# A first head group made in three copies, a middle chain in the ring of maxima, and local attention by twos

## The chip, the core and the metric

The kernel runs on one core of one Trainium2 chip. A core has five engines with an instruction stream each: TensorE (PE, matmuls into the eight banks of PSUM), VectorE (DVE), ScalarE (ACT), GpSimd (POOL) and SyncE (SP, which here only issues transfers). Each stream runs in order, and engines wait for each other on semaphores. The metric is the device time of one execution in microseconds (us).

## The reference

The input x is 2 batches of 1024 tokens of 128 channels. Four layers follow each other, each of them `x = x + layer(layernorm(x))`; cut to what matters:

```python
def attn_a(x, W, b):                 # 16 heads of 8 channels, causal over all 1024 tokens
    q, k, v = split(einsum('btc,oc->bto', x, W) + b)
    att = where(tril, einsum('bhtd,bhsd->bhts', q, k) / sqrt(8), -inf)
    return einsum('bhts,bhsd->bhtd', softmax(att), v)

def ffn(x, weight_q, weight_scale, bias):   # int8 rows of x times int8 weights
    x_scale = max(max(abs(x), -1), 1e-6) / 127
    x_q = clip(round(x / x_scale), -128, 127)
    return (x_q @ weight_q.T) * x_scale * weight_scale + bias

def attn_b(x, ...):                  # 16 heads of 64 channels
    h = rmsnorm(x) * norm_w
    q, k, v = h @ w_q, h @ w_k, h @ w_v
    idx = top_k(h @ scorer_w + scorer_b, 32)      # 32 picked tokens of each batch
    # each token looks at the earlier ones of its window of 128 and at the earlier picked ones
    attn = softmax(concat(local scores, scores of picked keys))
    return (attn_local @ v + attn_picked @ v[idx]) @ w_out

x = x + attn_a(layernorm(x)); x = x + ffn(layernorm(x))
x = x + attn_b(layernorm(x)); x = x + ffn(layernorm(x))
```

## The kernel before

**Front.** x is loaded batch by batch and normalised on DVE (`first_moments`, `first_rows`), turned by PE (`first_turn`, hT) and multiplied by the weights (`first_product`: two halves of 512 tokens each of q, k and v). The scores must keep f32 precision through bf16 matmuls, so each query and key is split in three bf16 parts (`high`, `middle`, and a last rest: hi, mid, lo). The parts lie in stacks of 72 rows (`qst` and `kst`, three of each), 3 parts x 3 parts x 8 channels, so that one matmul sums all products of parts. A stack holds one group of four heads. SP fills it with 18 transfers of 64 KB (`load_part`, eight rows of 1024 tokens for four heads each).

**Attention a** has eight steps q (2 batches x 4 head groups). Before a step, 22 units of row maxima are found (`maximum`): PE forms the scores and adds the causal mask into one of two ring slots (PSUM banks 0-1 and 2-3), and DVE reduces them (L858, `max_drained`). The 128 x 32 maxima are split in three bf16 parts (`split_maxima`), turned by PE (L1396), copied (`copy_rows`, nT) and sent by SP as three more rows of the query stack (`load_rows`). The step proper is `score` on PE (L1435, into banks from 4 on by `SCORE_BANK`), exp on ACT (L1226), the mask on POOL (L664), `weigh` on PE (L1456) and `gather` through the ring (L1471). The maxima of step q+1 run between the scores of step q.

**The middle chain** f(i) is, for batch i, the linear layer between the attentions and the normalisation, scorer and pick of 32 tokens for attention b. On PE it has the pieces xt (turn of the rounded rows), mu0 and mu1 (the int8-style product), ht0 and ht1 (turn of the normalised rows hn), sc0 and sc1 (scorer), sp, hg, kg, vg0 and vg1 (picked tokens, their keys and values). f(0) runs inside steps q = 4 to 7, all its PE pieces through bank 6; therefore the scores use three banks up to q = 3 and two after it. f(1) runs inside the first local steps.

**Local attention** has 16 steps s of 128 tokens. On PE a step is pg (turn of the probabilities of picked tokens of the step before), p0 to p3 (turn of its local probabilities by four heads), s0 to s2 (scores of this step), g, w0 to w3 (weighing), q0 to v1 (projections, two steps ahead) and `out`. ACT copies each turned piece and makes the exponentials e0a to e2b, DVE adds masks and finds maxima and sums, POOL multiplies the probabilities by the inverse sums (n0 to n2, L777 and L778). The last linear layer runs behind it in five units g(0) to g(4).

**What sets the order.** Each piece has a time in a table (`F_PE`, `B_PE`, `G_PE`, `FIRST_AT`, and so for DVE, ACT and POOL); all pieces of an engine are sorted by these times when the program is written, and stand in its stream in that order. `PSUM` banks are given out along the PE order (`place`, `free`, `taken`). `keep_busy(n)` issues n matmuls of 512 columns whose results nothing uses: 6 at the start, 16 before the first maxima, 2 behind each of the first 22 units, 8 before the first turn of maxima, and 10 before the first score.

Of the kernel before, what the change touches and what calls it, by code (L numbers as in the profile page):

```python
# [5 lines left out]
F32 = mybir.dt.float32  # L6
# [19 lines left out]
MROWS = ROWS + PARTS  # L26
VCOLS = 16
# [40 lines left out]
MAX_START, STEP_START = 36.0, 62.0  # L68
# [35 lines left out]
def max_time(q, k):  # L104

    if q == 0:
        widths = [P * (t + 1) * n for t, _, n in MAX_UNITS]
        return MAX_START + (STEP_START - MAX_START - 1) * sum(widths[:k]) / sum(widths)
# [17 lines left out]
def gather_time(q):  # L126
# [7 lines left out]
F_DVE = [("sa1", 0.0), ("sb1", 1.0), ("rq1", 2.0), ("hi0", 2.6), ("hi1", 3.4), ("lo0", 4.2), ("lo1", 5.0), ("sz", 7.6), ("cl", 12.2),  # L134
         ("rd0", 13.2), ("rd1", 14.2), ("ac00", 19.0), ("ac01", 20.0), ("ac10", 21.0), ("ac11", 22.0),
# [11 lines left out]
def f_time(b, offset):  # L147

    if b == 1:
        return START_B + 8.0 + 1.45 * offset  # L150
    if offset >= TOP:
        return start_a(STEPS_A - 1) + 1.0 + offset - TOP
    return gather_time(GROUPS - 1) + 3.5 + 1.9 * offset
# [3 lines left out]
B_PE = [("pg", 0.0), ("p0", 0.45), ("s0", 1.05), ("g", 2.15), ("p1", 3.3), ("w0", 3.85), ("s1", 4.45), ("p2", 5.55), ("w1", 6.1),  # L157
        ("s2", 6.7), ("p3", 7.5), ("w2", 8.05), ("q0", 8.6), ("w3", 9.6), ("q1", 10.1), ("k0", 10.95), ("k1", 11.95),
        ("v0", 12.95), ("v1", 13.85), ("out", 14.75)]
B_ACT = [("pg", 0.5), ("p0", 1.0), ("e0a", 3.1), ("p1", 3.8), ("e0b", 4.4), ("p2", 6.05), ("e1a", 6.6), ("e1b", 7.6), ("p3", 8.0),  # L160
         ("q0", 9.6), ("o0", 10.2), ("o1", 10.7), ("e2a", 10.9), ("q1", 11.1), ("e2b", 11.4), ("k0", 12.0), ("k1", 13.0),
         ("v0", 13.9), ("v1", 14.8)]
B_DVE = [("s0", 2.05), ("s1", 5.5), ("n0", 7.5), ("s2", 8.7), ("n1", 10.1), ("n2", 12.2), ("out", 16.6)]
B_POOL = [("n0", 8.9), ("n1", 11.5), ("n2", 13.3)]
# [6 lines left out]
G_PE = [("xt", 9.0), ("mu0", 11.5)]  # L171
G_DVE = [("rq", 0.5), ("sz", 3.8), ("zm", 5.2), ("cl", 6.5), ("rd", 7.3), ("ac0", 13.0)]
G_ACT = [("xc", 10.3)]
G_POOL = [("n1", 0.8), ("n2", 1.7), ("n3", 2.6), ("bi", 6.6), ("ad0", 14.5)]
# [31 lines left out]
def f_items(table):  # L206
    return [(f_time(b, offset), "f", name, b) for b in range(BATCH) for name, offset in table]
# [1503 lines left out]
```

## Time and profile before

| what | value |
|---|---|
| time, median of 3 runs | 667.58 us (667.55 to 669.77) |
| profiled execution: time, span | 669.85 us, 668.0 us |
| mean granted TensorE clock of it | 0.955 of full speed |
| PE busy | 594.2 us (89%) |
| DVE busy | 440.6 us (66%) |
| ACT busy | 393.6 us (59%) |
| POOL busy | 253.1 us (38%) |
| first maximum on DVE, first score on PE | at 40.89 us, at 72.76 us |
| first `out` of local attention, the 15th | at 372.04 us, at 643.69 us |

Busy is the time in which an engine has an instruction at work, and the shares are of the span. A granted clock of 1.00 is 2.4 GHz, one of 0.50 is 1.2 GHz; a mean between them is a mix of stretches at either level. The profiled execution is 2.27 us longer than the median of the runs, and the span is 1.85 us shorter than its execution.

### The profile page before, as it was taken

How to read it: one execution, taken by the hardware profiler on the slowest of the kernel's cores; microseconds unless marked ns; L12 is line 12 of the kernel's file. 1: busy time of each engine (PE TensorE's matmuls, PEld its weight loads, DVE VectorE, ACT ScalarE, POOL GpSimd, SP SyncE). 2: the span in 40 equal slices, each digit the busy share in tenths (PEclk: the TensorE clock that was granted, in tenths of full speed). 3: DMA queues.
4: the chain of work that ended last, by engine and by line, in shares of the span. 5: the costliest groups of instructions: out<-in, count | busy, mean ns of one | idle time of the engine just before them, and what ended most of it. 6: DMA issues, size and time to landing. Idle time of an engine off the chain costs nothing.

```text
span 668.0 us, 13359 instructions
## 1 busy us (share of the span) xinstructions
PE 594.2 (89%) x4872; PEld 360.3 (54%) x4872; DVE 440.6 (66%) x1256; ACT 393.6 (59%) x852; POOL 253.1 (38%) x486
## 2 busy tenths in 40 slices
PE   5699899999999897997999979799997989998974
PEld 3353334444443342432547757567776767776763
DVE  6459477877879686856656768369557565455554
ACT  2640366766665574556567656666556756765762
POOL 3150206132233552854021666933335333344341
PEclk9799699999998998979999999999998989998998
DMA  3345103133413040000000000000000000000000
GB/s 91 59 68 79 19 1 57 20 104 109 60 30 45 17 58 2 2 0 2 1 2 1 3 0 2 2 1 1 1 2 0 18 1 17 2 1 17 1 1 17
DMA packets 13686, 15.29 MB, mean 23 GB/s; under 512 B 2574, under 2 KB 8593, under 8 KB 13621
## 3 DMA queue, kind: packets, MB, share of 16 engines
q1 hardware_dynamic: 13351, 14.17, 11.3%
q8 instruction: 39, 0.64, 0.4%
q10 hardware_dynamic: 270, 0.26, 0.3%
q14 instruction: 26, 0.21, 0.1%
HBM read 3.67 MB, written 1.05 MB: 7 GB/s over the span
## 4 chain that ended last, share of the span: by engine, by line
PE 57%; DVE 20%; ACT 8%; POOL 7%; issue 5%; DMA 2%; ACTq 0%; SPq 0%; POOLq 0%; DVEq 0%
PE PS L1456 9%; DVE neg L858 8%; PE PS L1410 7%; PE PS L1435 7%; PE PS L1570 6%; PE PS L1592 4%; PE PS L1607 4%; PE PS L1566 4%; PE PS L1639 3%; PE PS L1648 3%; DVE pr L1048 2%; ACT probs L1226 2%; PE PS L1354 2%; PE PS L1630 2%; POOL z L708 2%
## 5 line engine op out<-in xcount | busy, mean ns | idle before, releaser
L1226 ACT ACTIVATE probs<-PS 128x512 f32<-128x512 f32 (+1 forms) x304 | 160.7, 576 | 120.7 <-PE PS L1435 117.4
L858 DVE TENSOR_REDUCE neg<-PS 128x1 f32<-128x640 f32 (+7 forms) x176 | 172.7, 1026 | 69.3 <-PE PS L1413 68.6
L664 POOL TENSOR_SCALAR_AFFINE_SELECT probs<-probs 128x128 f32<-128x128 f32 (+2 forms) x176 | 60.7, 349 | 164.2 <-ACT probs L1226 160.7
L1435 PE MATMUL PS<-qst,kst 75*128 75x512 bf16 (+3 forms) x384 | 103.0, 340 | 13.5 <-ACT probs L1226 8.9
L1295 ACT ACTIVATE pr<-pr,nmin 128x160 f32<-128x160 f32 x256 | 90.0, 419 | 28.0 <-DVE nmin L1048 28.0
L1410 PE MATMUL PS<-kst,qst 72*128 72x512 bf16 (+3 forms) x384 | 101.7, 342 | 5.3 <-DVE neg L858 3.1
L1048 DVE CUSTOM_DVE_ANT_0 pr<-PS,masks 128x160 f32<-128x160 f32 x256 | 66.0, 319 | 39.7 <-PE PS L1592 39.5
L1456 PE MATMUL PS<-probs,va 128*16 128x512 f32 (+3 forms) x768 | 76.6, 517 | 2.5 <-POOL probs L664 2.5
L1435 PEld LDWEIGHTS PS<-qst,kst 75*128 75x128 bf16 x384 | 32.1, 100 | 60.9 <-ACT probs L1226 33.5
L1060 DVE TENSOR_REDUCE sums<-pr 128x6 f32<-128x960 f32 (+1 forms) x48 | 49.9, 1039 | 22.2 <-ACT pr L1295 21.6
L777 POOL TENSOR_TENSOR prg<-pr,inv 128x192 f32<-128x192 f32 (+1 forms) x45 | 21.7, 482 | 109.8 <-DVE inv L1062 109.6
L1410 PEld LDWEIGHTS PS<-kst,qst 72*128 72x128 bf16 x384 | 34.0, 100 | 51.2 <-DVE neg L858 24.5
L778 POOL TENSOR_TENSOR pr<-pr,inv 128x768 f32<-128x768 f32 (+1 forms) x45 | 59.8, 1329 | 0.0
L1413 PE MATMUL PS<-causal,identb 128*128 128x128 bf16 x256 | 53.9, 225 | 0.0
L1592 PE MATMUL PS<-kT,qT 64*128 64x160 f32 x512 | 48.3, 318 | 0.0
L1570 PE MATMUL PS<-hT,wk 128*128 128x128 f32 x256 | 38.0, 298 | 8.7 <-ACT qT L1282 5.1
L1274 ACT ACTIVATE pT<-PS 128x512 f32<-128x512 f32 x64 | 37.5, 587 | 12.5 <-PE PS L1607 12.3
L1639 PE MATMUL PS<-pT,vw 128*64 128x128 f32 x512 | 42.8, 289 | 1.8 <-ACT pT L1274 1.7
L1607 PE MATMUL PS<-ident,pr 128*128 128x128 f32 x256 | 42.0, 288 | 1.7 <-DVEq L941 1.1
L1592 PEld LDWEIGHTS PS<-kT,qT 64*128 64x128 f32 x512 | 36.7, 188 | 8.6 <-issue 6.4
L1570 PEld LDWEIGHTS PS<-hT,wk 128*128 128x128 f32 x256 | 33.8, 207 | 12.0 <-ACT qT L1282 7.4
L1456 PEld LDWEIGHTS PS<-probs,va 128*16 128x16 f32 x768 | 17.5, 98 | 39.4 <-issue 21.0
(186 smaller groups left out, 859.5 us busy)
## 6 DMA issues: line engine op xcount, KB each, us to landing
qst<-parts SPq DMA_DIRECT2D x72, 64.0 KB
kst<-parts SPq DMA_DIRECT2D x69, 64.0 KB
xs<-in_L_attn_a_x_dram SPq DMA_DIRECT2D x2, 512.0 KB, 5.9
out_dram<-xs SPq DMA_DIRECT2D x3, 256.0 KB, 2.2
qst<-nT SPq DMA_DIRECT2D x32, 6.0 KB
wk<-in_L_attn_b_w_k_dram SPq DMA_DIRECT2D x1, 512.0 KB, 3.7
wv<-in_L_attn_b_w_v_dram SPq DMA_DIRECT2D x1, 512.0 KB, 4.5
wq<-in_L_attn_b_w_q_dram SPq DMA_DIRECT2D x1, 512.0 KB, 5.4
```

The source lines that it names most:

```text
L664: pool.affine_select(out=v, in_=v, compare_op=ALU.is_ge, fill=zero, base=0, pattern=[[0, nh], [1, P]], channel_multiplier=-1).then_inc(mas ...
L858: dve.tensor_reduce(neg[:, q % 2, h0:h0 + nh, t], src, X, ALU.max, negate=True).then_inc(max_drained, 1)
L1048: ins = dve.tensor_tensor_reduce(pr[par][:, h0 + h], PS[:, slot + h % 2, KEYS * (h // 2):KEYS * (h // 2 + 1)], masks[at[0]][:, at[1]], 1.0 ...
L1226: act.activation(probs[:, at % PROB_SLOTS, 0:nh * wide], PS[:, SCORE_BANK[q, u], 0:nh * wide], ACT.Exp).then_inc(exped, 1)
L1295: ins = act.activation(pr[par][:, h], pr[par][:, h], ACT.Exp, bias=nmin[:, par, h:h + 1], scale=-1.0)
L1410: mm = pe.matmul(PS[:, bank, at:at + ws], qst[i][0:ROWS, h, P * t:P * (t + 1)], kst[i][0:ROWS, h, s0:s0 + ws], start=True, stop=not last_p ...
L1435: mm = pe.matmul(PS[:, bank, n * wide:(n + 1) * wide], kst[i][0:MROWS, h0 + n, P * j:P * (j + 1)], qst[i][0:MROWS, h0 + n, lo_:lo_ + wide] ...
L1456: mm = pe.matmul(PS[32 * h:32 * h + VCOLS, 7, lo_ - BANK * c:BANK], va[:, q // GROUPS, q % GROUPS, j, h], probs[:, s, (h % per) * wide:(h ...
L1570: mm = pe.matmul(bank[:, P * r:P * (r + 1)], (wq if name[0] == "q" else wk)[:, c:c + P], h, start=True, stop=True)
L1592: mm = pe.matmul(PS[:, slot + half, KEYS * k:KEYS * (k + 1)], qT[rows, par, h0 // 2 + k], kT[rows, par, h0 // 2 + k], start=True, stop=True)
L1607: mm = pe.transpose(bank[:, P * r:P * (r + 1)], src, ident[:])
L1639: mm = pe.matmul(out_of(s, g, r), vw[:, s % 2, 4 * g + r], pT[:, 4 * g + r], start=False, stop=True, skip_group_check=True)
```

## The change

Four things change.

1. **The first head group.** Weights `wTr` with three copies of the four heads' columns (96 rows) give q and k of the first group straight in three copies (`qkr`), by four matmuls of 96 x 512. Their parts (`partsr`) are made from 96-row tiles on ACT, DVE and POOL, one half of the tokens after the other, and go to the stacks by 12 transfers of 24 rows x 4 heads x 512 tokens, six for each half with a semaphore each (`first_loaded`). The ordinary q and k of batch 0 are made behind them and feed the later groups. x of batch 0 comes by halves, the weights come on ACT's queue, the rests of batch 0 go from DVE to POOL, POOL makes batch 1's normalised rows, and v of batch 0 and all products of batch 1 stand between the first maxima. PE's `keep_busy(16)` before these maxima and its `keep_busy(2)` behind each are left out.
2. **SP's queue.** The loads of the second and third stack stand ahead of and behind the first group's rows of maxima, and the small loads behind both; rows are three transfers (one for each part) where they were four.
3. **f(0) in the ring.** xt, mu0, mu1, ht0, ht1, sc0 and sc1 take turns with the maxima in the ring slots instead of bank 6, so that the scores have three banks through q = 6.
4. **Local attention by twos.** p0 and p1, s0 and s1, w0 and w1, p2 and p3 stand together on PE, and ACT's copies and exponentials follow; the pieces of f(1) and g have a time of their own in the step (`F_SECOND`, `G_*`), on DVE and POOL mostly between the step's reductions.

```diff
+F_FIRST = {"xt": 18.5, "xc": 18.8, "mu0": 20.2, ..., "sv0": 39.8, "sv1": 41.8}
+AMONG_MAXIMA = ("xt", "mu0", "mu1", "ht0", "ht1", "sc0", "sc1")
+F_SECOND = {"sa1": (0, 0.9), "sb1": (0, 6.25), ..., "ht0": (3, 5.7), "hc0": (3, 6.25), "ht1": (3, 6.8), ...}
-B_PE = [("pg", 0.0), ("p0", 0.45), ("s0", 1.05), ("g", 2.15), ("p1", 3.3), ("w0", 3.85), ("s1", 4.45), ...
+B_PE = [("pg", 0.0), ("p0", 0.45), ("p1", 0.95), ("s0", 1.5), ("s1", 2.5), ("g", 3.55), ("w0", 4.6), ("w1", 5.15), ...
-SCORE_BANK = {(q, u): 4 + (q * NU + u) % (3 if q < GROUPS else 2) ...
+SCORE_BANK = {(q, u): 4 + (q * NU + u) % (3 if q < STEPS_A - 1 else 2) ...
...
+            for k in range(2):
+                cols = slice(BANK * k, BANK * (k + 1))
+                for part, made in enumerate((rep_hi, rep_mid, rep_lo)):
+                    sp.wait_ge(made[0], k + 1)
+                    sp.dma_start(qst[0][rows * part:rows * (part + 1), :, cols], partsr[:, 0, part, cols]).then_inc(first_loaded[k], 16)
+                    sp.wait_ge(made[1], k + 1)
+                    sp.dma_start(kst[0][part:ROWS:PARTS, :, cols], partsr[:, 1, part, cols]).then_inc(first_loaded[k], 16)
+            load(1)
+            load_rows(0)
+            load(2)
...
+            for k in range(2):
+                cols = slice(BANK * k, BANK * (k + 1))
+                for side in range(2):
+                    dve.wait_ge(rep_ready, 2 * k + side + 1)
+                    dve.tensor_scalar(qkr[:, side, cols], PS[0:COPIES, 4 + 2 * k + side, :], ...).then_inc(rep_full[side], 1)
+                for side in range(2):
+                    dve.wait_ge(rep_hi[side], k + 1)
+                    dve.tensor_tensor(restr[:, side, cols], qkr[:, side, cols], partsr[:, side, 0, cols], ...)
+            first_moments(2, 1, range(TILES))
...
+            first_rest(0)
+            first_low(0)
+            pool.wait_ge(inverted_first, 1)
+            for t in range(TILES):
+                ins = pool.tensor_scalar(xn[:, 1, t], xs[:, 1, t], mv[:, 1, t, 0:1], rstd[:, 1, t:t + 1], ALU.subtract, ALU.mult)
+            value_bias(0)
+            first_rest(1)
+            first_low(1)
...
+            def turn_free(r):
+                if r >= 2:
+                    before = RING_KEYS[r - 2]
+                    if before[0] == "f":
+                        taken(pe, before)
+                    else:
+                        pe.wait_ge(max_drained, COUNT[before] + 1)
...
                 if (q, k) == (0, 0):
-                    pe.wait_ge(bank_taken[7], PROJECT_USES[7])
-                    keep_busy(16)
...
+                    pe.wait_ge(first_loaded[0], 32 * PARTS)
...
                 mm.then_inc(max_scored, 1)
-                if q == 0:
-                    keep_busy(2)
```

PE's stream from the first turn of x to the first maxima, before (xn is the normalised x, ahT its turn, L1338 the `keep_busy` matmuls, L1354 and L1357 the products, L1410 and L1413 a unit of maxima and its causal mask):

```order
L1346 MATMUL PS<-ident,xn 128x128 x8
L1354 MATMUL PS<-ahT,wT 128x512 x4
L1357 MATMUL PS<-wT,ahT 128x128 x8
L1346 MATMUL PS<-ident,xn 128x128 x8
L1354 MATMUL PS<-ahT,wT 128x512 x4
L1357 MATMUL PS<-wT,ahT 128x128 x8
L1338 MATMUL PS<-causal,identb 128x512 x16
L1410 MATMUL PS<-kst_105,qst_102 128x128
L1413 MATMUL PS<-causal,identb 128x128
```

The same stretch of PE's stream now (L1474 is the turn, L1506 the product of three copies, L1482 and L1485 the ordinary products, L1547 and L1550 maxima and mask):

```order
L1474 MATMUL PS<-ident,xn 128x128 x8
L1506 MATMUL PS<-ahT,wTr 96x512 x4
L1482 MATMUL PS<-ahT,wT 128x512 x4
L1547 MATMUL PS<-kst_105,qst_102 128x128
L1550 MATMUL PS<-causal,identb 128x128
```

The 16 `keep_busy` matmuls, both batches' v and all of batch 1 are gone from the place ahead of the first maximum; they return, without the `keep_busy` matmuls, between the maxima.

SP's queue from the end of the first stack to the first group's rows of maxima, before (nT are the turned maxima, 103/106 and 104/107 the second and third stack):

```order
L562 DMA kst_105<-parts_129 8x4x1024 x3
L562 DMA qst_103<-parts_129 8x4x1024 x3
L562 DMA kst_106<-parts_129 8x4x1024 x3
...
L562 DMA kst_107<-parts_129 8x4x1024 x3
L598 DMA nw<-in_L_attn_b_norm_w_dram 128x1
L599 DMA scb<-in_L_attn_b_scorer_b_dram 1x1
L600 DMA scw<-in_L_attn_b_scorer_w_dram 128x1
L601 DMA w_scales<-in_L_ffn_weight_scale_dram 128x128
L602 DMA w_bias<-in_L_ffn_bias_dram 128x128
L592 DMA qst_102<-nT 3x8x128 x4
```

The same stretch of SP's queue now:

```order
L656 DMA kst_105<-partsr 24x4x512
L617 DMA qst_103<-parts_129 8x4x1024 x3
L617 DMA kst_106<-parts_129 8x4x1024 x3
L617 DMA qst_103<-parts_129 8x4x1024 x3
L617 DMA kst_106<-parts_129 8x4x1024 x3
L617 DMA qst_103<-parts_129 8x4x1024 x3
L617 DMA kst_106<-parts_129 8x4x1024 x3
L646 DMA qst_102<-nT 1x32x128 x3
L617 DMA qst_104<-parts_129 8x4x1024 x3
```

The 18 transfers of the third stack and the five small loads stood ahead of the rows and stand behind them now.

PE's stream in a local step without pieces of f or g, before (prg and pr are the probabilities, L1592 the scores, L1630 is g, L1639 the weighing, L1570 a projection):

```order
L1607 MATMUL PS<-ident,prg_113 128x128 x4
L1607 MATMUL PS<-ident,pr_111 128x128 x4
L1592 MATMUL PS<-kT,qT 128x160 x6
L1630 MATMUL PS<-pgT,vg_128 64x128 x16
L1607 MATMUL PS<-ident,pr_111 128x128 x4
L1639 MATMUL PS<-pT,vw 64x128 x4
L1592 MATMUL PS<-kT,qT 128x160 x6
L1607 MATMUL PS<-ident,pr_111 128x128 x4
L1639 MATMUL PS<-pT,vw 64x128 x4
L1592 MATMUL PS<-kT,qT 128x160 x4
L1607 MATMUL PS<-ident,pr_111 128x128 x4
L1639 MATMUL PS<-pT,vw 64x128 x4
```

And such a step now:

```order
L1742 MATMUL PS<-ident,prg_113 128x128 x4
L1742 MATMUL PS<-ident,pr_111 128x128 x8
L1727 MATMUL PS<-kT,qT 128x160 x12
L1765 MATMUL PS<-pgT,vg_128 64x128 x16
L1774 MATMUL PS<-pT,vw 64x128 x8
L1742 MATMUL PS<-ident,pr_111 128x128 x8
L1727 MATMUL PS<-kT,qT 128x160 x4
L1774 MATMUL PS<-pT,vw 64x128 x4
```

The second turn stands ahead of the step's first scores now, both of the first weighings behind g, and the last scores behind the fourth turn.

## Rows read from the trace of the kernel before

**Rows 1.** Windows of core 0: length, busy of PE, PEld, DVE, ACT, POOL; clock, DMA, GB/s:

```profile
0.00:40.89 40.89, 28.54 (x102) 15.81 (x103) 19.55 (x64) 21.70 (x54) 14.49 (x24) 0.87 0.34 73
40.89:62.33 21.44, 21.12 (x123) 9.31 (x122) 20.98 (x23) 1.61 (x3) 2.31 (x3) 1.00 0.54 76
62.33:72.76 10.43, 6.33 (x43) 3.06 (x42) 6.28 (x11) 0.00 (x0) 0.00 (x0) 0.97 0.48 65
```

**Rows 2.** Timeline of DVE in the front: start, length, instruction, idle before it and releaser:

```profile
12.47 1.64 DVE L800 BATCH_NORM_STATS2 raw<-xs 128x6 f32<-128x128 f32 x8
15.65 0.75 DVE L829 TENSOR_SCALAR qk<-PS,bcol 128x512 f32<-128x512 f32 x1 [0.55 <-PE PS L1354]
40.89 0.69 DVE L858 TENSOR_REDUCE neg<-PS 128x4 f32<-128x512 f32 x1 [14.23 <-PE PS L1413]
```

**Rows 3.** Timeline of SP's issues, first and last three of the three stack loads:

```profile
19.56 2.21 SPq L562 DMA_DIRECT2D qst<-parts  x3
...
60.88 2.10 SPq L562 DMA_DIRECT2D kst<-parts  x3
```

**Rows 4.** The chain that ended last, two places in the front: start, length:

```profile
28.39 6.75 PE PS L1354 x8
...
67.57 5.15 DMA qst<-nT
```

**Rows 5.** Timeline of POOL in the front: the four rests of batch 1:

```profile
34.22 4.52 POOL L648 TENSOR_TENSOR rest<-qk,parts 128x512 f32<-128x512 f32 x4 [5.07 <-ACT parts L1164]
```

**Rows 6.** POOL's groups by line: count, busy, mean ns of one, idle before:

```profile
L708 POOL TENSOR_SCALAR z<-xs,mv,zi 128x128 f32<-128x128 f32 x16 | 12.5, 793 | 4.4 <-DVE zi L909 4.4
```

**Rows 7.** Windows, columns as in group 1: start of step 0, steps 3 to 6:

```profile
72.10:85.70 13.60, 12.94 (x55) 5.57 (x56) 5.58 (x7) 5.75 (x11) 3.80 (x11) 0.50 0.00 1
...
109.83:139.69 29.86, 29.20 (x233) 12.93 (x234) 23.12 (x30) 20.25 (x41) 8.22 (x23) 1.00 0.24 42
...
200.05:237.86 37.81, 33.73 (x235) 13.43 (x234) 30.17 (x61) 21.50 (x41) 18.24 (x45) 0.91 0.25 35
237.86:275.17 37.31, 32.98 (x250) 14.27 (x251) 28.84 (x58) 22.07 (x41) 15.02 (x42) 0.95 0.14 20
275.17:314.13 38.96, 33.13 (x208) 12.38 (x208) 24.17 (x32) 22.27 (x43) 23.39 (x45) 0.91 0.01 2
```

**Rows 8.** PE's waits in steps 4, 5, 5 and 6: sum, count, longest:

```profile
PE PS L1435 <- ACT probs L1226: 1.4, 5, 0.5
PE PS L1435 <- ACT probs L1226: 1.6, 5, 0.5
PE PS L1485 <- DVEq L941: 2.0, 1, 2.0
PE PS L1435 <- ACT probs L1226: 3.2, 7, 0.6
```

**Rows 9.** Windows, columns as in group 1: local attention from `out` to `out`:

```profile
372.04:643.69 271.65, 247.03 (x2408) 193.10 (x2406) 167.33 (x724) 173.76 (x406) 122.62 (x188) 0.98 0.02 4
412.33:434.09 21.76, 18.20 (x178) 14.07 (x177) 9.83 (x45) 13.55 (x31) 20.63 (x36) 1.00 0.01 2
473.69:496.17 22.48, 22.16 (x206) 17.54 (x204) 10.68 (x48) 13.15 (x31) 6.93 (x9) 1.00 0.01 1
558.04:575.11 17.07, 16.75 (x169) 13.29 (x168) 8.71 (x43) 12.29 (x29) 5.26 (x7) 1.00 0.01 2
631.12:643.69 12.57, 10.82 (x134) 8.63 (x132) 7.71 (x41) 8.31 (x21) 2.42 (x4) 1.00 0.01 2
```

**Rows 10.** Timeline in local steps: ACT's copies, PE's keys, POOL's normalised rows:

```profile
417.19 6.22 POOL L716 TENSOR_SCALAR hn<-xs,mv,roots 128x128 f32<-128x128 f32 x8
...
577.53 0.60 ACT L1271 ACTIVATE pgT<-PS 128x512 f32<-128x512 f32 x1 [1.62 <-PE PS L1607]
...
589.24 1.16 PE L1570 MATMUL PS<-hT,wk 128*128 128x128 f32 x8 [0.32 <-ACT qT L1282]
```

**Rows 11.** PE's longest wait in the third local step: sum, count, longest:

```profile
PE PS L1607 <- POOL pr L778: 1.6, 1, 1.6
```

## The prediction before the run

> **What bounds the kernel now.** I read the windows first, cut at the marks of the stages, then the timelines of DVE, POOL and SP in the front, then PE's waits step by step, and last the chain that ended last. Four things are to be seen.
>
> The front is 40.89 us long before DVE gets its first maximum, and PE is busy for 28.54 us of it, much of that with matmuls that only keep it busy [rows 1]. DVE has its first product at 15.65 and its first maximum at 40.89, after 14.23 us without work [rows 2]. Between the two SP issues transfers of parts: the first three stand at 19.56 [rows 3], and the last stack ends at 60.88 + 2.10 = 62.98. So the front waits for the first stack. Then maxima run for 21.44 us, with PE (21.12) and DVE (20.98) both full [rows 1]. Then 10.43 us pass until the first score. The maxima's rows are in flight from 67.57 for 5.15 us, to 72.72, and the score follows at 72.76 [rows 1, 4].
>
> In attention a a clean step takes 29.86 us and is full of PE work (29.20) [rows 7]. Steps 4, 5 and 6, which hold f(0), take 37.81, 37.31 and 38.96, together 114.08, which is 24.50 over three clean ones. PE is idle 4.1, 4.3 and 5.8 us in them, and part of each runs at the lower clock.
>
> In local attention PE is again nearly full: 247.03 of 271.65 us [rows 9]. A clean step is 17.07 with PE at 16.75, and the last of the fourteen, which has fewer projections, is 12.57. Thirteen clean steps and that one are 234.48, so 37.17 us are excess: pieces of f(1) and g(0) to g(2), and waits around them. The fourth step is 21.76 with PE at 18.20, so 3.56 us of it are waits; the seventh is 22.48 with PE at 22.16, so it is work that cannot go away by being placed elsewhere in the step.
>
> **The front, term by term.** After the change DVE finishes eight half tiles of the first group before its maxima. The first product is there when it was, at about 14.7 to 15.7; I take 14.7, since x comes by halves and two fills of va are off DVE. Eight operations of 96 x 512 at the 0.72 us or so of the 0.75 us row [rows 2] end at 20.4. Then batch 1's moments follow: they ran from 12.47 until 15.1 [rows 2], so 2.6 us, and a reciprocal of 0.2. That gives the first maximum at 23.2 if the first half stack is there by then. Its last part is made at about 18.5 (POOL's 1.13 us per half tile, [rows 5]), and three issues took 2.21 us [rows 3], so with an issue of 0.7 and a landing of 2 it is there at about 21.5. So 40.89 becomes 23.2: **-17.7**.
>
> Some of it is given back, because PE now does batch 1's front between the maxima. POOL stands ahead of it: four rests and four low parts of batch 0 at 4.5 us each four [rows 5], then eight normalisations at 793 ns [rows 6], 6.3 us. This chain ends near 37.3, when PE wants the first turn at about 36.7 with a copy still to come: 2.3 us of waiting, and 1.6 for the second turn. The products themselves are work: the four of 512 columns took 6.75 us at the lower clock [rows 4], so 1.69 each there and about 0.85 at the full one, but DVE works off its slots meanwhile, so I count 0.35 for each of four, and 1.4 for v. Sum **+6.7**. Below: 3, if POOL's chain is there in time. Above: 13, if DVE is idle for all of PE's added work (6 us) and the turns wait twice as long.
>
> The rows of maxima do not stand behind the third stack and the small loads any more. Their three issues and a landing like that of an unloaded transfer (2 us) end some 5 us behind the last maximum; then the 10 `keep_busy` matmuls end last. I take 7.3 for 10.43: **-3.1**. Bounds: 0, if the second stack is not through before the last maximum, and -5.
>
> Step 0 starts with 13.60 us at the lower clock, PE busy for 12.94 of them [rows 7], which follows on that pause. At most half of 13.60, 6.8 us, can come back, at least nothing; with a shorter pause I take **-1.5**. The front gives -17.7 + 6.7 - 3.1 - 1.5 = **-15.6**, between -9 and -21.
>
> The `keep_busy` matmuls that go cost nothing by themselves: the 16 lie in a wait, and behind the units PE has slack only because DVE is as slow. In the row of the maxima the clock is 1.00 [rows 1], in the front before them 0.87. The Trainium skill ("TensorE: Matmul & The Clock Gate", Part 1: The HAM clock gate, What's actually happening) says that the lower level is the default and that activity releases it. By the trace the 13.60 us at 0.50 come right behind the pause of 10.43 us, with which that agrees; by the skill's rule taking filler out speaks against the change, and that is the second rival below.
>
> **The middle chain in the ring.** With three banks through q = 6, the waits for a score's bank should fall to those of clean steps. They were 1.4, 1.6 and 3.2 us [rows 8]; less 0.4 each that clean steps have too: **-5.0**. mu1 no longer waits 2.0 for bank 6 [rows 8]: **-2.0**. The clock means 0.91, 0.95 and 0.91 of these steps [rows 7] are 6.8, 3.7 and 7.0 us at the lower level, and cost at most half of it, 8.8. One stretch stands right behind mu1's wait; I take it and a second one: **-3.2**. Against it, a piece in the ring takes the slot of a unit of maxima until ACT or DVE has copied it: seven turns at 0.3, **+2.1**. Sum -8.1, between -3 (only waits, and turns at 0.6) and -14 (the clock too). Step 7 keeps two banks.
>
> **Local attention by twos.** Price of the new order in a clean step: p1 stands right behind pg and p0 and waits for ACT's copy, which takes 0.60 [rows 10], for about 0.35; v0 waits for k0's copy, now behind two exponentials, for about 0.43; k1's wait of 0.32 [rows 10] goes. So +0.46 for each of thirteen steps, **+6.0**; bounds 0 and 0.9.
>
> What the pieces cost over that, when they stand in gaps of DVE and POOL. The seventh step holds PE work only (22.16 - 16.75 = 5.4 us): +5.7. The fourth has ht0 behind POOL's eight normalised rows hn, 6.22 us [rows 10], while PE reaches ht0 about 6.1 us into the step and the rows end about 9: a wait of 2.9, and 2.9 of PE work, +5.8 where it was 4.69. For the others I leave 1.4 in the second and third together, 0.7 each in the fifth and sixth, and 0.2 in each of the seven later ones, in all 4.2, since their work on PE is small and the rest is to lie in gaps. Then after the change 6.0 + 5.7 + 5.8 + 4.2 = 21.7 stands in place of 37.2: **-15.5**. Bounds: -10 and -26, from 0.9 a step and from 0.
>
> The tail, behind the fifteenth `out`, has g(3) and g(4) as before, a little later placed: 0.
>
> **Sum.** -15.6 - 8.1 - 15.5 = -39.2. The profiled span of 668.0 becomes 628.8, its execution of 669.85 becomes 630.7, and the median of the runs, 2.27 lower than that execution, **about 628 us**. About 0.5%, some 3.3 us, is what a measurement of this kernel can tell from no change.
>
> **Rivals.**
> - *All gaps fit* (0.17). By twos costs nothing in a step, and POOL's chain is in time: front -19, middle -13, local -26. Time 610. For it: PE's rows show waits of only 0.3 us in a clean step. Against it: the fourth and seventh steps' work.
> - *The clock falls in the first maxima* (0.16), since 60 filler matmuls are out. Nearest row: 13.60 us at 0.50 in step 0 cost up to 6.8 [rows 7]. Time 635. For it: PE waits there for DVE and POOL now. Against it: PE was busy for 21.12 of 21.44 us, of which the fillers were a part only.
> - *The first stack is bound by its number of pieces* (0.11). Eighteen transfers of 32 rows were 576 pieces of 2 KB and took about 15.5 us; twelve of 96 rows are 1152 pieces of 1 KB. At the same time for each piece a half takes 15.5 us, the first maximum comes at about 32 and the second half holds up the ninth unit until 47: 15 us lost, time 643. Against it: each transfer spans more rows. The Trainium skill ("DMA: Bandwidth & Descriptors", Why a DMA increments its semaphore by 16 and not by 1) says that a transfer uses the largest number of engines up to 16 that divides the slowest dimension of both sides; that is 8 for 8 rows and 12 for 24. No row here shows it.
> - *Not faster* (0.04): the loop through POOL decides local attention. In one step PE waited 1.6 us for POOL's probabilities at pg [rows 11]. By twos, s2 and with it the last exponentials, sums and POOL's product come later, by about 0.5 us, and pieces of f and g stand ahead of them on DVE and POOL. The price is whatever the loop exceeds PE's 17.5 us by. It makes up for the other 23.7 us when thirteen steps come to (271.65 + 23.7 - 12.57) / 13 = 21.8 us each, 4.7 over a clean one. Time 668. Against it: POOL is busy only 122.62 of 271.65 us.
>
> My forecast has 0.52, with 620 to 638 as its own range. The range that leaves out no more than 2 in 10 takes in the first two rivals and most of the third: 610 to 645. Faster 0.95, same 0.02, slower 0.03.
>
> **What would show it.** First maximum near 23 and first score near 58 in place of 72.76; PE waits for POOL's normalised rows between the maxima; a granted clock near 1.00 there. Steps 4 to 6 of 33 to 36 us each with scores waiting under 0.5 us in each. Clean local steps of 17.3 to 17.8 with p1 and v0 waiting for ACT; the fourth step near 23, with ht0 waiting for hn, the seventh near 23. The prediction would be wrong if the first half stack lands after 26, if a stretch of the maxima shows 0.50, or if clean local steps exceed 18.5.

## The result and the profile after

The changed kernel takes 649.3 us (median of 4 runs, 648.31 to 650.13) where the kernel before takes 668.5 us beside it: a ratio of 0.9711, 95% interval 0.9685 to 0.9738. Faster it is, by 19 us where the prediction said 40; 649.3 lies above the range of 610 to 645. Medians and ratios here and below are of the fast executions of a kernel; two are left out as slow, one of 698.28 us of the kernel before and one of 634.86 us of the kernel with three edits and 1 filler.

The windows of the changed kernel, cut at the same marks as before (length, busy of PE, PEld, DVE, ACT, POOL, clock, DMA, GB/s; the core's own first maximum, start of the split, first score and first gather are at 24.72, 54.18, 67.53 and 99.38):

```profile
0.00:24.72 24.72, 17.07 (x54) 8.41 (x55) 15.43 (x55) 10.09 (x28) 12.49 (x22) 1.00 0.33 92
24.72:54.18 29.46, 26.68 (x126) 15.03 (x125) 21.71 (x23) 16.18 (x36) 22.54 (x22) 0.77 0.30 56
54.18:67.53 13.35, 9.29 (x42) 4.63 (x40) 9.05 (x10) 2.76 (x10) 6.22 (x5) 0.62 0.20 38
67.53:99.38 31.85, 31.14 (x244) 13.34 (x242) 24.92 (x31) 22.45 (x45) 11.45 (x28) 1.00 0.29 41
...
189.00:229.01 40.01, 35.23 (x233) 14.02 (x234) 30.03 (x62) 21.16 (x42) 18.42 (x47) 0.85 0.29 41
229.01:264.20 35.19, 31.40 (x251) 14.51 (x249) 28.89 (x58) 20.96 (x40) 14.89 (x40) 0.98 0.10 14
264.20:303.30 39.10, 34.37 (x207) 12.66 (x208) 24.26 (x32) 22.50 (x44) 23.05 (x45) 0.86 0.01 1
303.30:350.02 46.72, 43.85 (x286) 24.60 (x285) 26.06 (x69) 25.88 (x57) 8.15 (x21) 0.83 0.01 1
...
367.02:621.98 254.96, 235.64 (x2407) 191.15 (x2405) 164.79 (x716) 173.06 (x405) 120.90 (x177) 0.99 0.01 4
621.98:648.40 26.42, 13.83 (x124) 11.32 (x124) 13.16 (x50) 7.80 (x16) 10.39 (x22) 0.78 0.07 21
```

The first line answers to the first of [rows 1]: 40.89 became 24.72. The next two answer to its second and third, 21.44 and 10.43, and both grew, at a clock of 0.77 and 0.62 where it was 1.00 and 0.97. Steps 4 to 6 take 114.30 us where they took 114.08 [rows 7], at a clock of 0.85, 0.98 and 0.86 where it was 0.91, 0.95 and 0.91. Step 7 takes 46.72, at 0.83, where it took 40.41 at 1.00. Local attention, 254.96, answers to 271.65 [rows 9].

So the change gave about what was expected of it at its two ends, 16.2 and 16.7 us, and lost 11 us of that between them and 2 in the tail. A window over steps 4 to 7, first of the changed kernel, says how:

```profile
189.00:350.02 161.02, 144.85 (x974) 65.79 (x975) 109.25 (x219) 90.50 (x181) 64.51 (x150) 0.87 0.10 14
```

And the same four steps of the kernel before:

```profile
200.05:354.54 154.49, 136.96 (x975) 61.67 (x975) 109.27 (x218) 91.87 (x180) 64.23 (x150) 0.94 0.10 14
```

PE is idle for 161.02 - 144.85 = 16.2 us now and was for 17.5: a little less waiting. But as many matmuls (974 and 975 records) are busy for 144.85 us in place of 136.96. That is the same work at a lower clock, 0.87 for 0.94. Of the 7.9 us that PE is busy longer, 1.2 lie in steps 4 to 6 and 6.7 in step 7. A second profiled execution of this program, told of below, has PE busy for 140.97 us in these steps, so this cost differs between executions.

### The profile page after: what moved, and what is told of

It is laid out like the page before. It is cut to its first block, busy times and chain, and to the rows that moved or that the text cites. A ratio compares the mean times of both kernels' runs of the same rounds, so it can differ in the third digit from the quotient of the medians.

```text
span 648.4 us, 13279 instructions
## 1 busy us (share of the span) xinstructions
PE 582.0 (90%) x4824; PEld 361.2 (56%) x4824; DVE 441.6 (68%) x1248; ACT 396.4 (61%) x868; POOL 278.4 (43%) x508
## 4 chain that ended last, share of the span: by engine, by line
PE 35%; ACT 12%; DVE 4%; POOL 3%; issue 3%; POOLq 0%; DVEq 0%; ACTq 0%
ACT pr L1411 5%; PE PS L1727 5%; PE PS L1742 4%; PE PS L1701 4%; PE PS L1783 4%; PE PS L1774 3%; PE PS L1591 3%; PE PS L1570 3%; PE PS L1765 2%; PE PS L1705 2%; ACT pT L1390 2%; ACT boT L1419 1%; DVE sums L1147 1%; POOL hn L808 1%; ACT pgT L1387 1%
## 5 line engine op out<-in xcount | busy, mean ns | idle before, releaser
L1342 ACT ACTIVATE probs<-PS 128x512 f32<-128x512 f32 (+1 forms) x304 | 158.0, 578 | 116.1 <-PE PS L1570 114.6
L1547 PE MATMUL PS<-kst,qst 72*128 72x512 bf16 (+3 forms) x384 | 105.7, 354 | 14.0 <-DVE neg L944 6.4
L1570 PE MATMUL PS<-qst,kst 75*128 75x512 bf16 (+3 forms) x384 | 101.7, 344 | 4.6 <-ACT probs L1342 4.3
L1411 ACT ACTIVATE pr<-pr,nmin 128x160 f32<-128x160 f32 x256 | 86.8, 418 | 22.3 <-DVE nmin L1135 22.3
L1547 PEld LDWEIGHTS PS<-kst,qst 72*128 72x128 bf16 x384 | 34.1, 103 | 65.7 <-DVE neg L944 28.5
L1570 PEld LDWEIGHTS PS<-qst,kst 75*128 75x128 bf16 x384 | 32.1, 101 | 44.8 <-ACT probs L1342 21.8
L1550 PE MATMUL PS<-causal,identb 128*128 128x128 bf16 x256 | 56.2, 233 | 0.0
L1727 PE MATMUL PS<-kT,qT 64*128 64x160 f32 x512 | 44.3, 312 | 0.0
L1390 ACT ACTIVATE pT<-PS 128x512 f32<-128x512 f32 x64 | 36.1, 595 | 13.2 <-PE PS L1742 13.1
L1742 PE MATMUL PS<-ident,pr 128*128 128x128 f32 x256 | 39.0, 290 | 3.7 <-ACT pgT L1387 2.8
L1591 PEld LDWEIGHTS PS<-probs,va 128*16 128x16 f32 x768 | 17.7, 99 | 42.3 <-issue 22.7
L1774 PE MATMUL PS<-pT,vw 128*64 128x128 f32 x512 | 39.3, 288 | 0.3 <-ACT pT L1390 0.3
L1701 PE MATMUL PS<-wv,hT 128*128 128x512 f32 x64 | 32.1, 618 | 7.1 <-ACT kT L1400 7.1
L1705 PE MATMUL PS<-hT,wq 128*128 128x128 f32 x256 | 38.2, 295 | 0.0
```

Of the source, the lines that this page charges most:

```text
L1342: act.activation(probs[:, at % PROB_SLOTS, 0:nh * wide], PS[:, SCORE_BANK[q, u], 0:nh * wide], ACT.Exp).then_inc(exped, 1)
L1411: ins = act.activation(pr[par][:, h], pr[par][:, h], ACT.Exp, bias=nmin[:, par, h:h + 1], scale=-1.0)
L1547: mm = pe.matmul(PS[:, bank, at:at + ws], qst[i][0:ROWS, h, P * t:P * (t + 1)], kst[i][0:ROWS, h, s0:s0 + ws], start=True, stop=not last_p ...
L1570: mm = pe.matmul(PS[:, bank, n * wide:(n + 1) * wide], kst[i][0:MROWS, h0 + n, P * j:P * (j + 1)], qst[i][0:MROWS, h0 + n, lo_:lo_ + wide] ...
L1591: mm = pe.matmul(PS[32 * h:32 * h + VCOLS, 7, lo_ - BANK * c:BANK], va[:, q // GROUPS, q % GROUPS, j, h], probs[:, s, (h % per) * wide:(h ...
L1727: mm = pe.matmul(PS[:, slot + half, KEYS * k:KEYS * (k + 1)], qT[rows, par, h0 // 2 + k], kT[rows, par, h0 // 2 + k], start=True, stop=True)
```

## The experiments

The runs come from several chips (the four rows from "POOL's low parts later" on from a second one, the last row from a third), so times of different chips are compared by the ratio to the kernel before, which ran beside each. The marks come from one profiled execution each: first gather, steps 4 to 7 (fourth to eighth gather), and local attention (first to fifteenth `out`).

| run | median us | ratio, 95% interval | first gather | steps 4-7 | local |
|---|---|---|---|---|---|
| changed kernel | 649.3 | 0.9711, 0.9685 to 0.9738 | 99.38 | 161.0 | 254.96 |
| fillers behind 14 units | 645.6 | 0.9676, 0.9621 to 0.9730 | 96.95 | 157.0 | 253.77 |
| 1 filler before first score | 647.8 | 0.9722, 0.9654 to 0.9790 | 99.00 | 158.4 | 253.66 |
| f(0) in bank 6, old times | 640.2 | 0.9604, 0.9540 to 0.9668 | 96.87 | 153.5 | 253.62 |
| old order of a local step | 648.6 | 0.9716, 0.9658 to 0.9774 | 97.63 | 161.1 | 256.39 |
| POOL's low parts later | 643.9 | 0.9632, 0.9591 to 0.9673 | 92.30 | 165.5 | 253.90 |
| ht0, ht1 later | 641.5 | 0.9593, 0.9552 to 0.9635 | 98.45 | 161.5 | 249.37 |
| f(0) in bank 6, new times | 640.9 | 0.9579, 0.9521 to 0.9636 | 96.71 | 159.5 | 253.74 |
| old places of f(1) and g | 658.5 | 0.9857, 0.9807 to 0.9906 | 97.14 | 161.3 | 266.32 |
| changed kernel again | 646.3 | 0.9678, 0.9632 to 0.9724 | 97.53 | 156.9 | 253.86 |
| three edits | 634.9 | 0.9492, 0.9459 to 0.9525 | 92.09 | 155.6 | 249.10 |
| three edits, 1 filler | 626.8 | 0.9353, 0.9305 to 0.9400 | 90.68 | 156.3 | 249.10 |
| ring, two banks | 648.9 | 0.9699, 0.9654 to 0.9743 | 97.47 | 160.8 | 254.97 |

Where the code is the same up to a mark, the rows show how far executions differ. Eight rows are the changed kernel up to the first gather (the changed kernel twice, both with f(0) in bank 6, the old order, ht0 and ht1 later, the old places, and the ring with two banks): it comes at 96.71 to 99.38. Eight rows have the changed kernel's local attention, and it takes 253.62 to 254.97.

### Fillers behind the first maxima again

```diff
                 mm.then_inc(max_scored, 1)
+                if q == 0 and k >= 8:
+                    if k == 8:
+                        pe.wait_ge(bank_taken[7], PROJECT_USES[7])
+                    keep_busy(2)
...
```

The lines left out move batch 1's products to banks 4 to 6.

> The changed kernel, with two keep_busy matmuls again behind each of the first group's last 14 units of maxima (28 in all), which write bank 7; batch 1's products use banks 4 to 6 only, so that bank 7 is free for them. Theory 1, the lower clock: the stretch at half clock from 36.1 to 46.4 us goes, the maxima take 24 to 26 us in place of 29.46, and the first gather comes 3 to 5 us sooner than at 99.38. Theory 2, the forecast's own, that PE's added work and POOL's rows set the length of the stretch: 28 matmuls more on PE are 6 us more work, and the first gather comes 0 to 6 us later.

The stretch of 10.3 us at half clock in the maxima did go. It is the first line here, of the changed kernel; the second is the same stage of this run, from its first maximum at 23.78 on, at a clock of 0.94:

```profile
36.10:46.40 10.30, 9.86 (x33) 4.94 (x32) 6.69 (x8) 2.16 (x4) 7.68 (x8) 0.50 0.35 54
```

```profile
23.78:52.50 28.72, 26.39 (x153) 15.78 (x152) 21.47 (x23) 16.38 (x37) 22.66 (x22) 0.94 0.31 57
```

But the stage is hardly shorter, 28.7 for 29.5 us: the 28 matmuls are work too, and PE is busy for 26.39 us in place of 26.68. The first gather, at 96.95, lies within the 96.71 to 99.38 of the eight rows without these fillers. Theory 1 is right about the clock and wrong about the time, which it put at 24 to 26 us. That leaving out these 28 fillers cost the 20 us is out; the other 32 that the change leaves out were not put back.

### One filler before the first score

```diff
-                    keep_busy(10).then_inc(kept_busy, 1)
+                    keep_busy(1).then_inc(kept_busy, 1)
```

> The changed kernel, with 1 keep_busy matmul in place of 10 before the first score. If these matmuls end last before the first score, it comes at about 64.1 in place of 67.53 (9 of them at 0.38 us). If the rows of maxima land last, it moves by less than 0.5 us. If the clock needs this work to rise, the first gather gains less than the first score does, or nothing: a step 0 with half a clock for 7 us more costs 3.5 us.

The first score comes at 61.80 in place of 67.53, and the first gather at 99.00 in place of 99.38, at the upper end of what the eight rows have. The low clock took all of it back:

```profile
58.00:75.10 17.10, 16.81 (x71) 7.16 (x70) 10.85 (x13) 5.76 (x12) 4.71 (x12) 0.50 0.44 64
61.80:99.00 37.20, 36.65 (x243) 15.72 (x242) 26.43 (x32) 22.89 (x45) 11.45 (x28) 0.82 0.30 43
```

Step 0 takes 37.20 us in this run and 31.85 in the changed kernel, with one matmul's record between them (243 and 244). The stretch at half clock is 17.1 us long here; in the nine profiles with ten fillers and the same split ahead of them it is 6.8 or 10.2 us long. So the fillers end last before the first score, and taking them out gains nothing there.

### f(0) through bank 6 again

```diff
-AMONG_MAXIMA = ("xt", "mu0", "mu1", "ht0", "ht1", "sc0", "sc1")
+AMONG_MAXIMA = ()
-F_FIRST = {"xt": 18.5, "xc": 18.8, ...
+F_FIRST = {}
-    return gather_time(GROUPS - 1) + 3.5 + 1.85 * offset
+    return gather_time(GROUPS - 1) + 3.5 + 1.9 * offset
-SCORE_BANK = {(q, u): 4 + (q * NU + u) % (3 if q < STEPS_A - 1 else 2) ...
+SCORE_BANK = {(q, u): 4 + (q * NU + u) % (3 if q < GROUPS else 2) ...
...
```

The lines left out move PE's wait for the last score in bank 6 from sp to xt, the first piece that now uses it.

> The changed kernel, with f(0) in bank 6 again, two banks for scores from step 4 on, and the times of f(0) as before the change. Theory 1, that turns in the ring bring the longer stretches at half clock: the steps 4 to 7 take about 154.5 us as in the kernel before, in place of 161.0, and show some 17 us at half clock in place of 41. Theory 2, that the clock falls there by the place of the waits in time and not by the turns: still 159 to 163. Theory 3, the forecast's, that three banks save 5 us of waits and mu1's 2: 165 or more.

Theory 1 came out: 153.45 us for steps 4 to 7, with 13.7 us at half clock in place of 41.0, and 640.2 us where the three other kernels measured beside it took 645.6 to 648.6. The window of the four steps:

```profile
187.11:340.56 153.45, 135.33 (x976) 61.70 (x976) 109.41 (x219) 91.79 (x180) 65.01 (x150) 0.96 0.10 14
```

PE waits more than in the changed kernel, 18.1 us for 16.2, and is done 7.6 us sooner, because its matmuls take 135.33 us and not 144.85. Most of that is step 7, 40.74 us for 46.72; steps 4 to 6 take 112.71 for 114.30.

### The ring with two banks, and bank 6 with the new times

Two runs take that edit apart. The first keeps the ring and gives up the third bank (the last pair of lines above alone):

> The changed kernel, f(0) still in turns in the ring, but scores in two banks from step 4 on, as before the change. Theory 1, the forecast's, that the third bank saves the scores' waits (6.2 us in steps 4 to 6 before, 1.9 in the changed kernel): steps 4 to 6 take 4 to 5 us more than the 114.5 of the changed kernel. Theory 2, that PE, when it waits less for banks, waits as long for DVE's maxima and POOL's masks: 113.5 to 116, with the waits for DVE and POOL shorter by what the score waits grow.

```profile
187.70:348.53 160.83, 144.16 (x975) 64.31 (x975) 109.69 (x219) 92.02 (x180) 64.73 (x150) 0.89 0.10 14
```

Steps 4 to 6 take 114.2 us, and the time is that of the changed kernel: the third bank is worth nothing here, theory 2. Step 4 shows it in PE's waits. With two banks (sum, count, longest):

```profile
PE PS L1547 <- DVE neg L944: 1.7, 4, 0.5
PE PS L1570 <- ACT probs L1342: 1.7, 5, 0.8
PE PS L1591 <- POOL probs L756: 0.7, 1, 0.7
```

With three, in the changed kernel:

```profile
PE PS L1547 <- DVE neg L944: 2.2, 5, 0.5
PE PS L1591 <- POOL probs L756: 1.9, 1, 1.9
```

The wait of 1.7 us for a score's bank (ACT) is gone, and those for the maxima and for POOL's masks are longer by 1.7 together.

The second keeps the new times and goes back to bank 6:

> The changed kernel, with f(0) in bank 6 and two banks for scores from step 4 on, but all times of the tables as in the changed kernel. Theory 1, that turns in the ring cost the time: steps 4 to 7 take 153 to 155 us, as with the old times (153.4). Theory 2, that the new times of f(0)'s pieces on DVE and POOL cost it: 158 to 161, as in the changed kernel.

Its profiled execution took 159.5 us for the four steps, and theory 2 would have it. But that execution was the slowest of its four: they took 638.58, 638.68, 643.13 and 644.31 us at mean clocks of 0.964, 0.964, 0.956 and 0.948. By the medians it stands with the old times (0.9579 and 0.9604), below the three measurements with the ring (0.9711, 0.9699, and 0.9678 of the changed kernel's second one, whose interval touches theirs). So the turns in the ring cost about 1%, and neither the times nor the third bank can be told from nothing. The profile of this run alone is inconclusive: it has 30.7 us at half clock in steps 4 to 7, as much as the changed kernel's second execution. Over all profiles, the nine with the ring have 31 to 51 us there and the four with bank 6 have 14 to 31; the kernel before had 17.

### The order of a local step, and the places of the pieces

The old order (`B_PE`, `B_ACT`, `B_DVE` and `B_POOL` of before the change) under the new places:

> The changed kernel, with the order of a local step as before the change, and the new places of the pieces of f(1) and g. Theory 1, that the gain of local attention comes from the places of the pieces: from the first to the fifteenth out 254 to 258 us, clean steps 17.07. Theory 2, that by twos is what frees the gaps: 264 to 272, with waits for the probabilities where pieces stand. The forecast gave the new order a price of 0.46 us a clean step: by it 249.

The old places under the new order:

```diff
 def second_time(name):
-    return start_b(F_SECOND[name][0]) + F_SECOND[name][1]
+    offset = OLD_OFFSET[name]
+    return START_B + 8.0 + 1.45 * offset
...
```

The lines left out give the pieces of g their old times too.

> The changed kernel, with the pieces of f(1) and g at the times they had before the change, under the new order of a local step. Theory 1, that the places make the gain: from the first to the fifteenth out 266 to 272 us in place of 255. Theory 2, that the order by twos makes it: 255 to 258. The run with the old order and the new places took 256.4.

```profile
365.81:622.20 256.39, 243.74 (x2407) 190.88 (x2405) 164.84 (x718) 172.65 (x406) 121.15 (x178) 0.99 0.01 4
```

```profile
365.02:631.34 266.32, 240.51 (x2407) 192.88 (x2406) 166.96 (x723) 173.30 (x406) 122.28 (x185) 0.98 0.02 4
```

The first line is the old order, 1.4 us over the changed kernel's 254.96; the second the old places, 11.4 us over it. Most of the gain is the places'. The two edits account for 12.8 of the 16.7 us; the other 3.9 were not taken apart. By twos is worth about 0.1 us a clean step, 17.07 to 16.99, where the forecast had it cost 0.46.

### ht0 and ht1 behind the projections

```diff
-            "ht0": (3, 5.7), "hc0": (3, 6.25), "ht1": (3, 6.8), "hc1": (3, 7.3), ...
+            "ht0": (3, 9.6), "hc0": (3, 10.15), "ht1": (3, 10.7), "hc1": (3, 11.2), ...
```

> The changed kernel, with ht0 and ht1 of batch 1 behind the fourth local step's q0 and q1 in place of between its first and second weighings (times 9.6 and 10.7 for 5.7 and 6.8). Theory 1, that PE's wait of 3.90 us for POOL's hn makes that step long and lets the clock fall behind it: the step goes from 27.0 (25.7 in the runs with a shorter low stretch) to 20 to 21, and no stretch at half clock follows. Theory 2, that the wait moves with ht0, since POOL ends hn 9.7 us into the step: 23 to 24. Theory 3, that scorer and pick come too late then: the gain is given back in the next three steps.

The fourth local step of the changed kernel, which answers to the second line of [rows 9], and its place in the timelines of POOL and PE, which answers to the first of [rows 10]:

```profile
404.05:431.06 27.01, 22.18 (x182) 16.22 (x180) 11.01 (x48) 14.48 (x32) 23.50 (x39) 0.87 0.00 1
```

```profile
409.29 6.22 POOL L808 TENSOR_SCALAR hn<-xs,mv,roots 128x128 f32<-128x128 f32 x8
...
415.57 1.12 PE L1640 MATMUL PS<-ident,hn 128*128 128x128 f32 x4 [3.90 <-POOL hn L808]
```

And the same step of this run:

```profile
403.68:424.00 20.32, 19.68 (x181) 14.12 (x179) 11.01 (x48) 14.14 (x32) 18.99 (x34) 1.00 0.01 2
```

20.32 us in place of 27.01 (25.76 in the second execution, whose low stretch is shorter), with the clock at 1.00: 3.9 us were the wait and most of the rest the low clock behind it. The step after costs 1 us more (18.02 for 17.09), the others nothing. Theory 1.

### POOL's low parts behind the split of the maxima

```diff
             first_rest(1)
+            pool.wait_ge(neg_chain, 4)
             first_low(1)
```

> The changed kernel, with POOL waiting for the end of the first group's split of maxima before it makes batch 1's four low parts (128x512 each). Theory 1, that DVE's four small operations of the split take 0.62 to 1.09 us each (0.18 and 0.19 before the change) because POOL's 128x512 operations hold what both read through: they take 0.2 each, the split 0.75 in place of 3.9, and the first score and the first gather come some 3 us sooner than without the wait. Theory 2, that they wait for something else: both stay within 0.5 us. POOL's chain then ends about 1.5 us later, ahead of the first masks.

DVE's split of the first maxima, and POOL beside it, in the changed kernel:

```profile
53.61 4.49 POOL L728 TENSOR_TENSOR parts<-rest,parts 128x512 bf16<-128x512 f32 x4
...
54.18 0.62 DVE L950 CAST nparts<-neg 128x32 bf16<-128x32 f32 x1
54.84 1.09 DVE L952 TENSOR_TENSOR nrest<-neg,nparts 128x32 f32<-128x32 f32 x1
55.96 1.06 DVE L954 CAST nparts<-nrest 128x32 bf16<-128x32 f32 x1
57.06 1.09 DVE L956 TENSOR_TENSOR nparts<-nrest,nparts 128x32 bf16<-128x32 f32 x1
```

The same with the wait:

```profile
53.23 0.18 DVE L951 CAST nparts<-neg 128x32 bf16<-128x32 f32 x1
53.45 0.19 DVE L953 TENSOR_TENSOR nrest<-neg,nparts 128x32 f32<-128x32 f32 x1
53.67 0.18 DVE L955 CAST nparts<-nrest 128x32 bf16<-128x32 f32 x1
53.89 0.19 DVE L957 TENSOR_TENSOR nparts<-nrest,nparts 128x32 bf16<-128x32 f32 x1
...
54.16 4.49 POOL L728 TENSOR_TENSOR parts<-rest,parts 128x512 bf16<-128x512 f32 x4 [1.45 <-DVE nparts L957]
```

DVE's four small operations had been held up by POOL's four. The split takes 0.85 us in place of 3.97, PE's wait for it 0.5 in place of 3.6, and then something that was not expected in this size: no stretch at half clock follows it. The first line is the low stretch of the changed kernel, the second this run from the split to the first score:

```profile
56.60:66.90 10.30, 8.23 (x37) 4.36 (x38) 6.70 (x8) 0.36 (x1) 3.80 (x3) 0.50 0.22 43
```

```profile
53.23:60.46 7.23, 5.80 (x41) 2.98 (x40) 5.79 (x10) 2.76 (x10) 6.30 (x5) 1.00 0.15 41
```

So the first score comes at 60.46 and the first gather at 92.30, 4.4 to 7.1 us sooner than in the eight rows and not 3. All ten profiles without POOL's wait have a stretch at half clock there, and none of the three with it (this run and the two with three edits). What the front gains, steps 4 to 7 lose in part in the profiled execution: 165.5 us, the clock at 0.85. The ratio, 0.9632, is below both measurements of the changed kernel, but its interval overlaps that of the second.

### The changed kernel again, and the edits together

> The changed kernel once more, on the chip of the two runs beside it. If its time differs between executions by the stretches at half clock alone, its first gather comes at 97 to 99.5, the steps 4 to 6 take 114 to 119 and step 7 takes 42 to 47, and span and mean clock go together as in the runs so far.

Four executions took 642.13, 644.39, 648.22 and 648.60 us at mean clocks of 0.951, 0.943, 0.936 and 0.936. In the profiled one, of 642.13 us, step 7 has no stretch of 17.1 us at half clock as in the first profile, and takes 42.37 in place of 46.72; steps 4 to 6 are alike (114.55 for 114.30).

> The changed kernel with three of the edits tried alone: f(0) in bank 6 with two banks and its old times, POOL's low parts of batch 1 behind the split of the first maxima, and ht0 and ht1 of batch 1 behind q0 and q1 of the fourth local step. If the causes are apart from each other the gains add up: first gather at 91 to 93, steps 4 to 7 in 153 to 155 us, local attention 248 to 250, about 628 us in all. If the low clock only moves to other places, as it did where the front alone was mended (steps 4 to 7 took 165.5), steps 4 to 7 take 160 or more and the time is 634 or more.

> As the run with three edits, and 1 keep_busy matmul in place of 10 before the first score. Where the clock is at its upper level there already, 9 of them are 2 us of work on the path: first score and first gather 1 to 2 us sooner. If they hold the clock up, step 0 shows a stretch at half clock and the first gather comes 1 to 3 us later.

Three edits give 634.9 us, 0.9492 of before, and with them the single filler is right: 626.8 us, 0.9353. In the profile the gains add up in the front and in local attention (92.09 and 249.10), and mostly in steps 4 to 7 (155.6). But that execution, of 629.66 us, was the fastest of six; the others took 633.54 to 636.03, and the median is the 634 or more that the expectation put down for a low clock that only moves to other places. Where it went in them no profile shows. The first gather comes another 1.4 us sooner with one filler, at 90.68: where no low clock lies behind the pause, the ten were 2 us of work. The medians lie 8.1 us apart, more than these 1.4; the granted clocks differ too (0.964 to 0.973 with one filler, 0.955 to 0.968 with ten), and why was not tried. Both kernels beat the one before and the changed one.

## Why the prediction was wrong, by its steps

Spans of one profiled execution each, in us; minus is a gain.

| step | predicted | measured |
|---|---|---|
| first maximum | -17.7 | -16.2 |
| maxima, with batch 1's front among them | +6.7 | +8.0 |
| split to first score | -3.1 | +2.9 |
| step 0 | -1.5 | -5.2 |
| steps 1 to 3 | 0 | -0.6 |
| steps 4 to 6, the ring | -8.1 | +0.2 |
| step 7 | 0 | +6.3 |
| last gather to first `out` | 0 | -0.5 |
| local attention | -15.5 | -16.7 |
| tail | 0 | +2.1 |
| sum | -39.2 | -19.6 |

Three steps hold the whole miss of 19.6 us: split to first score is 6.0 us off, the ring 8.3 and step 7 6.3. The other misses cancel, which is luck.

**First maximum: right, 1.5 us late.** It is at 24.72 where 23.2 was said, and DVE's chain ends last, as said. Its half tiles end at 21.8 (20.4 was said); the first half stack serves PE at 23.91 (21.5 was said). So the third rival, a first stack bound by its number of pieces, did not come.

**The maxima: right size, wrong reason.** The 8.0 us are not PE's wait for POOL's normalised rows. It never waits for them: POOL starts them at 35.24, and PE's first turn of them, at 39.50, runs without a wait. PE is busy for 26.68 of the 29.46 us, with batch 1's products among the maxima and 13.7 us at half clock, where a clock near 1.00 was forecast; a stretch of 0.50 was one of the prediction's own signs of being wrong. The second rival named the clock and priced it at 7 us on top. How much of the 8.0 us is the products and how much the clock is not shown, since the run with fillers puts other work in the place of what the clock gives back.

**Split to first score: failed.** The step "then the 10 `keep_busy` matmuls end last" was right, and the forecast's 7.3 us missed what stands ahead of them: POOL's work on batch 1, which the change moved under the split. The split took 3.1 us longer by it, PE fell to half clock in its wait, and its ten units of maxima and ten fillers ran at it. With POOL's wait the stretch takes 7.23 us, the forecast's own figure, in place of 13.35. The Trainium skill ("SBUF — State Buffer", Who interferes with whom) has the rule that would have shown it ahead: VectorE and GpSimd share a pair of ports as an exclusive lock, which the first to issue holds for its whole instruction; a VectorE operation with two SBUF inputs contends for it with a GpSimd instruction that reads SBUF, and a copy or cast can when it runs in a two-port mode. By that rule, and as an estimate from the trace, each of the four waits at most one POOL operation, 4.49 / 4 = 1.12 us; the trace agrees, with 0.44 to 0.90 us over the 0.18 and 0.19 that they take with POOL's wait.

**Step 0: better than said**, since the clock is at 1.00 in all of it: 31.85 for 37.07. The run with 1 filler shows what the fillers do for that.

**The ring: failed.** The waits for a score's bank fell as said, by 4.3 us of the forecast 5.0 (6.2 [rows 8] to 1.9), and mu1's 2.0 went too. Wrong is that they would be time: PE's idle time in steps 4 to 6 fell from 14.2 to 13.3 us only. PE met DVE's maxima, the copied rows nT and POOL's masks instead. These are waits of step 5, and then of step 6, of the changed kernel:

```profile
PE PS L1547 <- DVE nT L964: 1.7, 1, 1.7
```

```profile
PE PS L1591 <- POOL probs L756: 2.4, 2, 1.5
PE PS L1570 <- ACT probs L1342: 1.9, 4, 0.6
```

And "I take it and a second one: -3.2" for the clock has the wrong sign: PE's matmuls of these steps took 1.2 us more, not 3.2 less. Without the ring the time is about 1% shorter.

**Step 7, put at nothing: failed.** It took 6.3 us more, all of it PE busy longer at a clock of 0.83. It differs between executions, 42.37 to 46.72 for the same program, and is 40.74 in the run with f(0) in bank 6 and old times.

**Local attention: right in sum, by errors that cancel.** By twos costs nothing (+6.0 was said, -1.0 came), and the pieces cost more than the 15.7 that was said, about 21: the fourth step was named with its wait for hn, at 2.9 us and a step of 23, but it waited 3.9, and the clock fell, 27.0. The seventh is 23.29, "near 23". The lower bound of -26 "from 0" does not follow either: without the 6.0 the sum is -21.5.

**Tail: +2.1**, of which the runs show 23.96 to 26.44 for the same program or nearly; it was not tried apart.

**Left open:** why turns in the ring bring more half clock though PE waits less. In steps 4 to 7 of the changed kernel the stretches at 220.5 and 275.1 follow waits for POOL's masks of 1.9 and 1.5 us. In the ring with two banks the first of these waits is 0.7 us and no stretch starts there; but step 6 is longer, 40.58 for 39.10, and steps 4 to 7 take as long (160.83 and 161.02). The stretch of 17.1 us at 302.4, with waits of 0.5 and 0.6 us ahead of it, is missing in the other profiled execution of the same program. No run took the pattern of these waits apart.

## What to carry to other kernels

Where PE is nearly full, price a wait that goes by what PE meets next, and look at the granted clock of the stage before and after: PE's idle time and its busy time must be read together, since a stage with less idle can take longer. Work that is moved off DVE to POOL is not free while DVE does small operations on the critical chain; place it behind them. Placing pieces in the gaps of a step paid (11 us), and a piece placed ahead of what it reads cost 5 to 7 us in one step alone.

## What the runs showed of the hardware

The same program differs by 6.5 us between four executions on one chip (642.13 to 648.60), in step with its mean granted clock (0.951 to 0.936), and the two medians of the changed kernel, 646.3 and 649.3 (0.9678 and 0.9711 of the kernel before), differ with no cause in the code. And a stretch at half clock can follow a single short wait. Before the first score PE waited 3.59 us for the split; ahead of the stretch at 220.5 it waited 1.92 us for POOL's masks:

```profile
58.20 0.34 PE L1533 MATMUL PS<-identb,nparts 128*96 128x128 bf16 x1 [3.59 <-DVE nparts L956]
```

```profile
220.21 1.29 PE L1591 MATMUL PS<-probs,va 128*16 128x384 f32 x8 [1.92 <-POOL probs L756]
```

In that stretch PE is busy all the time and runs at half its clock:

```profile
220.50:230.70 10.20, 10.20 (x53) 4.88 (x46) 5.71 (x8) 4.02 (x8) 6.98 (x15) 0.50 0.53 68
```
